# A two-FFN, one-attention block on one core: attention scores computed in the four partition quadrants of TensorE instead of over all 128 partitions

## The chip, the core and the metric

The kernel runs on one core of one Trainium2 chip. The metric is the device time of one execution in microseconds. Engines are named as in the profile: PE is TensorE's matrix multiply, PEld its weight load, DVE VectorE, ACT ScalarE, POOL GpSimd, SP SyncE (it only issues DMAs here).

## The reference

```python
x = x + 0.5 * ffn(layernorm(x))      # routed FFN: 8 experts, 2 per token, and one shared expert
x = x + attention(layernorm(x))      # 16 heads of 8 columns
x = x + 0.5 * ffn(layernorm(x))

# attention
Q = heads(x @ Wq + bq); K = heads(x @ Wk + bk); V = heads(x @ Wv + bv)
scores = einsum('bhqd,bhkd->bhqk', Q, K) / sqrt(8)
ctx = einsum('bhqk,bhkd->bhqd', softmax(scores), V)
return ctx @ Wo + bo
```

x is 8 x 512 x 128 in float32: 8 batches of 512 tokens, model width 128. The FFN's hidden width is 512. Everything has to come out at float32 accuracy, so operands are split into a high and a low part (fp32r) and three products are made of each.

## The kernel before

The program is written engine by engine, with semaphores by hand. It has five stages: routing and shared expert of the first FFN; its 23 blocks of 512 expert rows; attention; routing and part of the shared expert of the second FFN; its 23 blocks and the rest.

**Routing.** For each batch POOL issues eight indirect DMAs (`pool_scatter`, L772) that sort token rows by expert. Before the first, it waits on `pads_in`, which counts the DMAs by which SP fills a DRAM row of zeros for attention (L1286) and the empty rows of the sorted table (L1288).

**Expert blocks.** POOL makes one low part of weights per block (L786) and sends the result rows of block k-3 by four indirect DMAs (L795). In blocks 0, 1 and the last two it also clears a quarter of `k_st` by a memset (L810), and it presets `v_st` (L813, L816).

**Attention.** A head's Q and K have 8 columns, and 24 rows hold the three products of their high and low parts. Four heads make a group g (G = 4 groups, R = 4 heads). Q of a group lies in `q_st[:, g, :]`: 96 rows of the four heads one under another, then 32 rows from MAX_ROW on. K lies in `k_st[:, g, r, :]` once for each head: its own 24 rows, all others zero, so that one product over 128 partitions gives one head's scores. SP loads both from DRAM (`stack`, L1215, L1217, L1221).

The scores are made twice. `scores` (L923) makes a 128 x 512 tile with the queries on the partitions; DVE takes the negated row maxima of two tiles at a time (`maxima`, L1089). The maxima of a group are split in two parts, transposed (`nmaxT`: L968, L1119) and stored by a DMA into rows of `q_st` (L1228), against which `k_st` has ones (L1263). `scores_t` (L934) then makes the transposed tile with the maxima already taken off, ACT takes the exponential (`prob`, L1026) into a ring of 8 buffers, and `context` (L946) multiplies four of these with V in four column groups.

PSUM: two banks take the transposed tiles (ST_BANK), four take the score tiles, so two pairs (S_BANK), one the context, one everything else (MISC_BANK).

A round t has 64 steps s (`round_`). Step s issues `scores_t(t, s)`, and some of `scores` for step s + 32, half a round ahead. At s = 1, 5, 9, ... it issues `context`. At the 17 steps of the table MISC it issues one other job, such as the projections q, k, v, the transposes, and router logits of another batch. The issue order of the score tiles, and the waits that matter here, are

```python
if j % 2 == 0:                                   # scores: first tile of a pair
    wait(pe, at["s_read"], STEPS // 2 * b + j // 2 - 1)   # the pair before the last is reduced
wait(pe, at["probs"], STEPS * b + s - 1)         # scores_t: exp of step s-2 is done
for j in {0: (s - 1,), 1: (), 2: (s - 2,), 3: (s - 2, s - 1)}[s % 4]:   # round_ of PE
if s % 4 in (0, 3):                              # round_ of DVE: one reduce of a pair
```

Rounds -2 and -1 only prepare, rounds 0 to 7 make the eight batches, rounds 8 and 9 finish. Each engine takes its instructions in order, so whatever waits holds up all behind it.

Of the kernel before, what the change touches and what calls it, by code (L numbers as in the profile page):

```python
# [18 lines left out]
F32 = mybir.dt.float32  # L19
# [8 lines left out]
P = 128  # L28
# [26 lines left out]
def macaron(nc, x_in, Wq, bq, Wk, bk, Wv, bv, Wo, bo, Wg, W1, b1, W2, b2, Ws1, bs1, Ws2, bs2, out):  # L55
    BATCH, SEQ, D = x_in.shape
    E, _, F = W1.shape
    H = 16
# [31 lines left out]
    q_dram, k_dram = [[nc.dram_tensor(f"{n}_stacks_{par}", (H, HK, SEQ), F32, kind="Internal").ap()  # L90
                       for par in range(2)] for n in ("q", "k")]
    zero_dram = nc.dram_tensor("zeros", (P - R * HK, SEQ), F32, kind="Internal").ap()

    ctx = ExitStack()
    with ctx:  # L95
# [71 lines left out]

        q_st = xb
        k_st = xT[:, :, :].rearrange("p (g r) n -> p g r n", r=R)
        MAX_ROW = R * HK  # L170
# [39 lines left out]
        qk_out = sem("qk_out"); stack_const = sem("stack_const")  # L210
# [554 lines left out]
        def pool_scatter(pool, f, b, rows):  # L765
            s = rt[f]
            if f == 0 and b == 0:
                pool.wait_ge(pads_in, 32)
# [14 lines left out]
        def pool_blocks(pool, s, count):  # L783
            def w2(k, par):
                pool.wait_ge(s["w2_hi"], k + 1)
                pool.tensor_tensor(w2_lo[:, par, :, :].rearrange("p c d -> p (c d)"), w2_raw[:, par, :],  # L786
                                   w2_hi[:, par, :, :].rearrange("p c d -> p (c d)").bitcast(F32), ALU.subtract)\
                    .then_inc(s["w2_lo"], 1)

            def send(k, par, half):  # L790

                pool.wait_ge(s["rows"], 2 * (k + 1))
                alone(pool)
                for j in range(SUB):
                    pool.indirect_dma_start(ys, bass.IndirectOffsetOnAxis(ap=result_i[:, par, j:j + 1], axis=0),  # L795
                                            y_rows[:, par, j, 0:D], None).then_inc(s["stored"][par], 16)

            def body(k, par, half):
                if exists(k, count):
                    w2(k, par)  # L800
                if exists(k - 3, count):
                    send(k - 3, 1 - par, half - 2 + par)
                if s is ex[0] and isinstance(k, int) and k < count:

                    if k == 0:
                        pool.wait_ge(sh[0]["h_ps"], FC * NSH)
                    if 2 <= k < count - 2:
                        return
                    g = k if k < 2 else k - count + 4
                    pool.memset(k_st[:, g, :, :].bitcast(F32), 0.0).then_inc(at["init"], 1)  # L810

                    if g == 1:
                        pool.memset(v_st[:, :, :, :, :], 0.0).then_inc(at["init"], 1)  # L813
                    if g == 3:
                        pool.wait_ge(at["init"], 4)
# [99 lines left out]
        def pe_attention(pe):  # L915
            def scores(b, j):

                g, qt, r = j // (QT * R), j // R % QT, j % R
                if j % (QT * R) == 0:
                    pe.wait_ge(stack_in[g % 2], 16 * (R + 2) * (G // 2 * b + g // 2 + 1))  # L920
                if j % 2 == 0:
                    wait(pe, at["s_read"], STEPS // 2 * b + j // 2 - 1)
                mm = pe.matmul(bank[:, S_BANK + j % 4, :], q_st[:, g, qt * P:(qt + 1) * P], k_st[:, g, r, :],  # L923
                               start=True, stop=True)
                if j % 2:
                    mm.then_inc(at["s_ps"], 1)

            def scores_t(b, s):

                g, kt, r = s // (QT * R), s // R % QT, s % R  # L930
                if s % (QT * R) == 0:
                    pe.wait_ge(nmax_in[g % 2], 16 * (G // 2 * b + g // 2 + 1))
# [64 lines left out]
            def round_(t, par, half):  # L997
                for s in range(STEPS):
# [15 lines left out]
            pe.wait_ge(stack_const, 16 * STACK_CONSTS)  # L1014
# [5 lines left out]
        STACK_CONSTS = R  # L1020
# [62 lines left out]
        def dve_attention(dve):  # L1083
            def maxima(b, j):

                g, qt, r = j // (QT * R), j // R % QT, j % R
                dve.wait_ge(at["s_ps"], STEPS // 2 * b + j // 2 + 1)
# [15 lines left out]
            def misc(t, par, half, step):  # L1103
# [10 lines left out]
                elif what == "nmaxT":  # L1114
# [3 lines left out]
                    wait(dve, nmax_in[1 - g % 2], 16 * (G // 2 * b + (g + 1) // 2))  # L1118
# [25 lines left out]
            def round_(t, par, half):  # L1144
                for s in range(STEPS):
# [26 lines left out]
                    if s % 4 in (0, 3):  # L1172
                        j = s - 1 if s % 4 == 0 else s - 2
# [27 lines left out]
        def sp_attention(sp):  # L1201
            def stack(b, par, g):
# [7 lines left out]
                if not isinstance(b, int) or b > 0:  # L1210
                    sp.wait_ge(at["st_ps"], STEPS * (b - 1) + QT * R * (g + 1))
                    alone(sp)
                elif g >= 2:
                    sp.wait_ge(at["s_ps"], QT * R // 2 * (g - 2) + 1)
                sp.dma_start(q_st[0:MAX_ROW, g, :].bitcast(F32),  # L1215
                             q_dram[par][R * g:R * (g + 1)].rearrange("r x n -> (r x) n")).then_inc(stack_in[g % 2], 16)
                sp.dma_start(q_st[MAX_ROW:P, g, :].bitcast(F32),  # L1217
                             zero_dram)\
                  .then_inc(stack_in[g % 2], 16)
                for r in range(R):  # L1220
                    sp.dma_start(k_st[HK * r:HK * (r + 1), g, r, :].bitcast(F32), k_dram[par][R * g + r])\  # L1221
                      .then_inc(stack_in[g % 2], 16)

            def maxima(b, g):
# [3 lines left out]
                sp.dma_start(q_st[MAX_ROW:MAX_ROW + 2 * R, g, :].bitcast(F32), nmaxT[:, :].bitcast(F32))\  # L1228
                  .then_inc(nmax_in[g % 2], 16)
# [30 lines left out]
            sp.wait_ge(at["init"], G + 2)  # L1260
            for r in range(R):
                row = MAX_ROW + 2 * r
                sp.dma_start(k_st[row:row + 2, :, r, :].bitcast(F32), probs[0:2 * G, 4, :])\  # L1263
                  .then_inc(stack_const, 16)
# [4 lines left out]
        def _(sp):  # L1269
# [15 lines left out]
            sp.wait_ge(dve_const, 1)  # L1285
            sp.dma_start(zero_dram, probs[MAX_ROW:P, 0, :]).then_inc(pads_in, 16)  # L1286
# [4 lines left out]
            sp.wait_ge(pads_in, 32)  # L1291
# [64 lines left out]
        def _(act):  # L1356
# [4 lines left out]
            act.wait_ge(at["init"], G + 2)  # L1361
# [22 lines left out]
DVE_CONSTS = 10  # L1384

# [22 lines left out]
```

## Time and profile before

| | us |
|---|---|
| median of 3 runs | 1118.27 |
| the runs | 1118.27, 1114.38, 1118.54 |
| profiled execution, its own time | 1123.19 |
| its span in the trace | 1121.4 |

The profile is one execution. Its own time is 4.9 us above the median; 1.8 us of it lie outside the span. Groups of instructions are given with their busy time and the mean duration of one; the duration of a matmul includes the time in which its last results drain, in which the next one already streams, so the distance from one start to the next says more about PE than the durations do. A bracket behind a row of the timeline is the engine's idle time before it, and what ended it.

### The profile page before, as it was taken

How to read it: one execution, taken by the hardware profiler on the slowest of the kernel's cores; microseconds unless marked ns; L12 is line 12 of the kernel's file. 1: busy time of each engine (PE TensorE's matmuls, PEld its weight loads, DVE VectorE, ACT ScalarE, POOL GpSimd, SP SyncE). 2: the span in 40 equal slices, each digit the busy share in tenths (PEclk: the TensorE clock that was granted, in tenths of full speed). 3: DMA queues.
4: the chain of work that ended last, by engine and by line, in shares of the span. 5: the costliest groups of instructions: out<-in, count | busy, mean ns of one | idle time of the engine just before them, and what ended most of it. 6: DMA issues, size and time to landing. Idle time of an engine off the chain costs nothing. (4 is left out here: it accounts for less than half of the span.)

```text
span 1121.4 us, 19017 instructions
## 1 busy us (share of the span) xinstructions
PE 959.7 (86%) x4864; PEld 622.4 (55%) x4864; DVE 850.1 (76%) x1941; ACT 706.3 (63%) x1232; POOL 440.6 (39%) x443
## 2 busy tenths in 40 slices
PE   2789599999327899999999899999997579999986
PEld 2667377777213444455454545555543467777764
DVE  5867589999236778788787778878872569999868
ACT  0456478888211566666666566667665368888884
POOL 2777348888710000101302013130303616888840
PEclk9989789999756999999999899999999689999998
DMA  6113434454123213131413113131100344555325
GB/s 178 49 46 128 119 104 150 151 157 145 45 69 106 80 35 110 35 96 33 129 35 102 46 35 114 32 110 34 54 3 20 112 121 137 152 161 162 105 84 172
DMA packets 86883, 105.33 MB, mean 94 GB/s; under 512 B 14552, under 2 KB 52568, under 8 KB 86808
## 3 DMA queue, kind: packets, MB, share of 16 engines
q1 hardware_dynamic: 76824, 83.90, 25.2%
q0 software_dynamic: 9984, 20.60, 5.4%
q8 instruction: 27, 0.44, 0.2%
q14 instruction: 48, 0.39, 0.1%
HBM read 62.41 MB, written 41.45 MB: 93 GB/s over the span
## 5 line engine op out<-in xcount | busy, mean ns | idle before, releaser
L1026 ACT ACTIVATE sb_probs<-banks 128x512 f32<-128x512 f32 x512 | 289.3, 598 | 166.0 <-PE banks L934 156.4
L1089 DVE TENSOR_REDUCE sb_nmax<-banks 128x2 f32<-128x1024 f32 x256 | 305.5, 1218 | 28.6 <-PE banks L923 23.2
L934 PE MATMUL banks<-sb_xb,sb_xT 128*128 128x512 f32 x512 | 235.4, 462 | 8.3 <-ACT sb_probs L1026 6.9
L795 POOL DMA_INDIRECT expert_rows<-sb_y_rows,sb_result_i x184 | 196.8, 1070 | 50.3 <-issue 49.9
L923 PE MATMUL banks<-sb_xT,sb_xb 128*128 128x512 f32 x512 | 197.8, 426 | 20.5 <-DVE sb_nmax L1089 19.5
L706 DVE TENSOR_TENSOR sb_h_lo<-banks,sb_h_hi 128x512 fp32r<-128x512 f32 x248 | 165.4, 686 | 44.9 <-ACT sb_h_hi L409 44.2
L934 PEld LDWEIGHTS banks<-sb_xb,sb_xT 128*128 128x128 f32 x512 | 97.0, 190 | 154.5 <-ACT sb_probs L1026 137.3
L409 ACT ACTIVATE sb_h_hi<-banks 128x512 fp32r<-128x512 f32 x248 | 148.7, 599 | 13.7 <-PE banks L296 1.8
L470 POOL TENSOR_SCALAR sb_vare<-sb_mv 128x4 f32<-128x4 f32 x24 | 5.6, 232 | 354.6 <-DVE sb_mv L463 354.4
L946 PE MATMUL banks<-sb_probs,sb_v_st 128*32 128x512 f32 x1024 | 137.1, 607 | 6.1 <-ACT sb_ctx_raw L1031 3.9
L403 ACT ACTIVATE banks<-banks,sb_b_col 128x512 f32<-128x512 f32 x184 | 122.5, 666 | 30.7 <-PE banks L296 19.6
L923 PEld LDWEIGHTS banks<-sb_xT,sb_xb 128*128 128x128 f32 x512 | 100.4, 198 | 56.4 <-DVE sb_nmax L1089 35.6
L772 POOL DMA_INDIRECT sorted_rows<-sb_y_rows,sb_row_i x64 | 62.4, 976 | 97.6 <-DVE sb_row_i L541 80.4
L294 PE MATMUL banks<-sb_xb,sb_w_hi 128*128 128x512 f32 x184 | 85.7, 466 | 11.0 <-DVE sb_w_lo L690 5.5
L786 POOL TENSOR_TENSOR sb_w_lo<-sb_w_raw,sb_w_hi 128x512 fp32r<-128x512 f32 x46 | 59.8, 1300 | 57.8 <-DVE sb_w_hi L696 57.1
L295 PE MATMUL banks<-sb_xb,sb_w_hi 128*128 128x512 f32 x184 | 74.5, 405 | 0.0
L296 PE MATMUL banks<-sb_xb,sb_w_lo 128*128 128x512 f32 x184 | 74.1, 403 | 0.0
L772 POOL DMA_INDIRECT sorted_rows<-sb_xn,sb_row_i x64 | 62.8, 982 | 27.8 <-issue 17.9
L294 PE MATMUL banks<-sb_h_hi,sb_w_hi 128*128 128x512 f32 x184 | 73.2, 398 | 0.1
L296 PE MATMUL banks<-sb_h_hi,sb_w_lo 128*128 128x512 f32 x184 | 73.0, 397 | 0.0
L295 PE MATMUL banks<-sb_h_lo,sb_w_hi 128*128 128x512 f32 x184 | 72.3, 393 | 0.0
L403 ACT ACTIVATE banks<-banks,sb_bs_col 128x512 f32<-128x512 f32 x64 | 42.4, 662 | 25.4 <-PE banks L296 24.6
(169 smaller groups left out, 1536.9 us busy)
## 6 DMA issues: line engine op xcount, KB each, us to landing
sb_w_raw<-in_L_ffn_W_dram SPq DMA_DIRECT2D x92, 256.0 KB
sb_x_rows<-sorted_rows SPq DMA_DIRECT2D x46, 260.0 KB
sb_picked<-expert_rows SPq DMA_DIRECT2D x16, 512.0 KB, 4.7
sb_xb<-q_stacks SPq DMA_DIRECT2D x32, 192.0 KB
sb_xT<-k_stacks SPq DMA_DIRECT2D x128, 48.0 KB
sorted_rows<-sb_no_tokens SPq DMA_DIRECT2D x16, 260.0 KB, 2.5
q_stacks<-sb_qk_hi SPq DMA_DIRECT2D x14, 256.0 KB
k_stacks<-sb_qk_hi SPq DMA_DIRECT2D x14, 256.0 KB
```

Of the source, the lines that this page charges most:

```text
L294: pe.matmul(o, wh, xh, start=first, stop=False)
L295: pe.matmul(o, wh, xl, start=False, stop=False)
L296: return pe.matmul(o, wl, xh, start=False, stop=last)
L403: act.activation(bank[:, H_BANK + c, :], bank[:, H_BANK + c, :], ACT.Relu, bias=bias)\
L409: act.activation(h_hi[:, c, :], bank[:, H_BANK + c, :], ACT.Copy).then_inc(s["h_hi"], 1)
L706: dve.tensor_tensor(h_lo[:, c, :], bank[:, H_BANK + c, :], h_hi[:, c, :].bitcast(F32), ALU.subtract)\
L795: pool.indirect_dma_start(ys, bass.IndirectOffsetOnAxis(ap=result_i[:, par, j:j + 1], axis=0), y_rows[:, par, j, 0:D], None).then_inc(s["s ...
L923: mm = pe.matmul(bank[:, S_BANK + j % 4, :], q_st[:, g, qt * P:(qt + 1) * P], k_st[:, g, r, :], start=True, stop=True)
L934: pe.matmul(bank[:, ST_BANK + s % 2, :], k_st[:, g, r, kt * P:(kt + 1) * P], q_st[:, g, :], start=True, stop=True).then_inc(at["st_ps"], 1)
L946: mm = pe.matmul(heads(bank, r, RP)[:, CTX_BANK, :], v_st[:, par, kt, g * R + r, :], probs[:, (R * q + r) % RING, :], start=kt == 0, stop= ...
L1026: act.activation(probs[:, s % RING, :], bank[:, ST_BANK + s % 2, :], ACT.Exp).then_inc(at["probs"], 1)
L1089: dve.tensor_reduce(nmax[:, g % 2, r - 1:r + 1, qt], bank[:, slot2:slot2 + 2, :], AX.X, ALU.max, negate=True).then_inc(at["s_read"], 1)
```

## The change

Q and K of a head now lie at partition 32 r of `q_st` and `k_st` alike: 24 rows of products, then two rows for the maxima (HM = 26), then six that are not read. One copy of K per group is left. A product reads only these 24 or 26 partitions. The DRAM stacks have 32 rows per head, whose last 8 are preset once at the start by four DMAs. The zero row, the memsets of `k_st` and the four DMAs of ones are gone. The maxima go to `q_st` by four DMAs instead of one, and the stacks come by two instead of six. The order of the score tiles is another: at every odd step both tiles of a pair, s first and then s-1. Each of them now increments the semaphore. DVE reduces a pair at every odd step.

```diff
-        k_st = xT[:, :, :].rearrange("p (g r) n -> p g r n", r=R)
-        MAX_ROW = R * HK
+        k_st = xT[:, 0:G, :]
+        HM = HK + 2
...
-                if s is ex[0] and isinstance(k, int) and k < count:
...
-                    pool.memset(k_st[:, g, :, :].bitcast(F32), 0.0).then_inc(at["init"], 1)
...
+                if s is ex[0] and isinstance(k, int):
+                    if k == 1:
                         pool.memset(v_st[:, :, :, :, :], 0.0).then_inc(at["init"], 1)
...
-                if j % 2 == 0:
+                if j % 2:
                     wait(pe, at["s_read"], STEPS // 2 * b + j // 2 - 1)
-                mm = pe.matmul(bank[:, S_BANK + j % 4, :], q_st[:, g, qt * P:(qt + 1) * P], k_st[:, g, r, :],
-                               start=True, stop=True)
-                if j % 2:
-                    mm.then_inc(at["s_ps"], 1)
+                pe.matmul(bank[:, S_BANK + j % 4, :], heads(q_st, r, HK)[:, g, qt * P:(qt + 1) * P],
+                          heads(k_st, r, HK)[:, g, :], start=True, stop=True).then_inc(at["s_ps"], 1)
...
-                pe.matmul(bank[:, ST_BANK + s % 2, :], k_st[:, g, r, kt * P:(kt + 1) * P],
-                          q_st[:, g, :], start=True, stop=True).then_inc(at["st_ps"], 1)
+                pe.matmul(bank[:, ST_BANK + s % 2, :], heads(k_st, r, HM)[:, g, kt * P:(kt + 1) * P],
+                          heads(q_st, r, HM)[:, g, :], start=True, stop=True).then_inc(at["st_ps"], 1)
...
-                    for j in {0: (s - 1,), 1: (), 2: (s - 2,), 3: (s - 2, s - 1)}[s % 4]:
+                    for j in (s, s - 1) if s % 2 else ():
...
-                    if s % 4 in (0, 3):
-                        j = s - 1 if s % 4 == 0 else s - 2
+                    if s % 2:
+                        j = s
...
-                sp.dma_start(q_st[MAX_ROW:MAX_ROW + 2 * R, g, :].bitcast(F32), nmaxT[:, :].bitcast(F32))\
-                  .then_inc(nmax_in[g % 2], 16)
+                for r in range(R):
+                    sp.dma_start(q_st[RP * r + HK:RP * r + HM, g, :].bitcast(F32),
+                                 nmaxT[2 * QT * r:2 * QT * (r + 1), :].bitcast(F32)).then_inc(nmax_in[g % 2], 16)
...
-            sp.dma_start(zero_dram, probs[MAX_ROW:P, 0, :]).then_inc(pads_in, 16)
+            for par in range(2):
+                for of, value in ((q_dram, 0), (k_dram, 4)):
+                    sp.dma_start(of[par][:, HK:RP, :], probs[:, value, :]).then_inc(pads_in, 16)
```

What it moves on PE, in a round with score tiles ahead, steps 42 to 45. The line of `scores_t` is L934 before and L924 now, `scores` L923 and L915, the transpose of a context L973 and L963, `context` L946 and L936. Before:

```order
L934 MATMUL banks<-sb_xb,sb_xT 128x512 [waits probs_att]
L923 MATMUL banks<-sb_xT,sb_xb 128x512 [waits s_read_att]
L934 MATMUL banks<-sb_xb,sb_xT 128x512 [waits probs_att]
L923 MATMUL banks<-sb_xT,sb_xb 128x512
L923 MATMUL banks<-sb_xT,sb_xb 128x512 [waits s_read_att]
L973 MATMUL banks<-sb_ident,sb_ctx_raw 128x128 [waits ctx_raw_att,nmaxT_att]
L973 MATMUL banks<-sb_ident,sb_ctx_raw 128x128 x3
L934 MATMUL banks<-sb_xb,sb_xT 128x512 [waits probs_att]
L923 MATMUL banks<-sb_xT,sb_xb 128x512
L934 MATMUL banks<-sb_xb,sb_xT 128x512 [waits probs_att]
L946 MATMUL banks<-sb_probs,sb_v_st 32x512 [waits probs_att]
L946 MATMUL banks<-sb_probs,sb_v_st 32x512 x3
```

and now:

```order
L924 MATMUL banks<-sb_xb,sb_xT 128x512 [waits probs_att] x2
L915 MATMUL banks<-sb_xT,sb_xb 128x512 [waits s_read_att]
L915 MATMUL banks<-sb_xT,sb_xb 128x512
L963 MATMUL banks<-sb_ident,sb_ctx_raw 128x128 [waits ctx_raw_att,nmaxT_att]
L963 MATMUL banks<-sb_ident,sb_ctx_raw 128x128 x3
L924 MATMUL banks<-sb_xb,sb_xT 128x512 [waits probs_att] x2
L915 MATMUL banks<-sb_xT,sb_xb 128x512 [waits s_read_att]
L915 MATMUL banks<-sb_xT,sb_xb 128x512
L936 MATMUL banks<-sb_probs,sb_v_st 32x512 [waits probs_att]
L936 MATMUL banks<-sb_probs,sb_v_st 32x512 x3
```

No score tile stands between the two transposed tiles any more, and a whole pair now stands between the second one and the context.

On DVE, steps 45 to 49, where the low part of K's projection (`sb_qk_lo`) waits for ACT. Before:

```order
L1141 TENSOR_TENSOR sb_qk_lo<-banks,sb_qk_hi 128x512 [waits qk_hi_att]
L478 TENSOR_SCALAR sb_y_rows<-sb_X,sb_mv,sb_rstd 128x128
L1089 TENSOR_REDUCE sb_nmax<-banks 128x2 [waits s_ps_att]
L478 TENSOR_SCALAR sb_y_rows<-sb_X,sb_mv,sb_rstd 128x128
L1089 TENSOR_REDUCE sb_nmax<-banks 128x2 [waits s_ps_att]
```

and now:

```order
L1078 TENSOR_REDUCE sb_nmax<-banks 128x2 [waits s_ps_att]
L478 TENSOR_SCALAR sb_y_rows<-sb_X,sb_mv,sb_rstd 128x128
L1130 TENSOR_TENSOR sb_qk_lo<-banks,sb_qk_hi 128x512 [waits qk_hi_att]
L478 TENSOR_SCALAR sb_y_rows<-sb_X,sb_mv,sb_rstd 128x128
L1078 TENSOR_REDUCE sb_nmax<-banks 128x2 [waits s_ps_att]
```

One reduce has moved ahead of the wait for ACT; before, both stood behind it.

On SP, one group's stacks and maxima in a round. Before:

```order
L1215 DMA sb_xb<-q_stacks 96x512 [waits st_ps_att]
L1217 DMA sb_xb<-zeros 32x512
L1221 DMA sb_xT<-k_stacks 24x512 x4
L1228 DMA sb_xb<-sb_nmaxT 8x4x128 [waits nmaxT_att]
```

and now:

```order
L1205 DMA sb_xb<-q_stacks 128x512 [waits st_ps_att]
L1205 DMA sb_xT<-k_stacks 128x512
L1213 DMA sb_xb<-sb_nmaxT 2x4x128 [waits nmaxT_att]
L1213 DMA sb_xb<-sb_nmaxT 2x4x128 x3
```

Six loads have become two, and one store of maxima has become four.

## Rows read from the trace of the kernel before

**Rows 1.** Windows: one full round; the last round, no scores ahead. Engines' busy time.
```profile
core 0: us, PE busy (x) PEld busy (x) DVE busy (x) ACT busy (x) POOL busy (x), PEclk, DMA share, GB/s
689.63:752.38 62.75, 60.48 (x335) 32.11 (x336) 52.97 (x113) 41.88 (x77) 12.26 (x14) 1.00 0.22 65
...
809.50:860.00 50.50, 47.00 (x259) 21.61 (x263) 27.14 (x68) 35.41 (x65) 9.74 (x12) 1.00 0.04 13
```

**Rows 2.** Timeline: one plain cycle of four steps on PE, ACT, DVE.
```profile
380.30 0.50 PE L934 MATMUL banks<-sb_xb,sb_xT 128*128 128x512 f32 x1
380.64 0.40 PE L923 MATMUL banks<-sb_xT,sb_xb 128*128 128x512 f32 x1
...
380.84 1.09 ACT L1026 ACTIVATE sb_probs<-banks 128x512 f32<-128x512 f32 x2 [0.83 <-PE banks L934]
380.87 0.39 PE L934 MATMUL banks<-sb_xb,sb_xT 128*128 128x512 f32 x1
...
381.60 2.36 DVE L1089 TENSOR_REDUCE sb_nmax<-banks 128x2 f32<-128x1024 f32 x2 [0.28 <-PE banks L923]
...
382.11 0.40 PE L934 MATMUL banks<-sb_xb,sb_xT 128*128 128x512 f32 x1
...
382.44 1.06 PE L946 MATMUL banks<-sb_probs,sb_v_st 128*32 128x512 f32 x8
383.43 0.19 PEld L934 LDWEIGHTS banks<-sb_xb,sb_xT 128*128 128x128 f32 x1 [0.84 <-ACT sb_probs L1026]
383.43 0.50 PE L934 MATMUL banks<-sb_xb,sb_xT 128*128 128x512 f32 x1
383.54 0.19 PEld L923 LDWEIGHTS banks<-sb_xT,sb_xb 128*128 128x128 f32 x1
```

**Rows 3.** Timeline, PE: first and last of the 128 contexts.
```profile
368.39 1.07 PE L946 MATMUL banks<-sb_probs,sb_v_st 128*32 128x512 f32 x8
...
859.58 1.06 PE L946 MATMUL banks<-sb_probs,sb_v_st 128*32 128x512 f32 x8 [0.99 <-ACT sb_probs L1026]
```

**Rows 4.** Timeline, PE and DVE: a job between two transposed tiles; PE held by DVE.
```profile
702.59 1.05 PE L981 MATMUL banks<-sb_wo,sb_ctxT 128*128 128x128 f32 x8
...
723.64 0.50 PE L923 MATMUL banks<-sb_xT,sb_xb 128*128 128x512 f32 x1 [0.55 <-DVE sb_nmax L1089]
...
732.70 0.69 DVE L1141 TENSOR_TENSOR sb_qk_lo<-banks,sb_qk_hi 128x512 fp32r<-128x512 f32 x1 [2.22 <-ACT sb_qk_hi L1063]
...
734.83 0.49 PE L923 MATMUL banks<-sb_xT,sb_xb 128*128 128x512 f32 x1 [0.68 <-DVE sb_nmax L1089]
```

**Rows 5.** The line L923 in rounds 4 and 5 (626.9 to 752.4): who ended its waits.
```profile
  DVE sb_nmax L1089: 9.3, 16
```

**Rows 6.** Timeline, POOL: first and last scatter of the first routing.
```profile
25.45 1.23 POOL L772 DMA_INDIRECT sorted_rows<-sb_xn,sb_row_i  x1 [9.12 <-DMA sorted_rows<-sb_no_tokens]
...
113.03 0.95 POOL L772 DMA_INDIRECT sorted_rows<-sb_xn,sb_row_i  x1 [0.31 <-issue]
```

**Rows 7.** Timeline, POOL: the late memsets of k_st, and the last scatter.
```profile
282.28 1.83 POOL L810 MEMSET sb_xT<- 128x2048 f32 x1
...
290.31 1.82 POOL L810 MEMSET sb_xT<- 128x2048 f32 x1
...
306.37 0.96 POOL L795 DMA_INDIRECT expert_rows<-sb_y_rows,sb_result_i  x1 [0.30 <-issue]
```

**Rows 8.** The page's costliest groups: the context.
```profile
L946 PE MATMUL banks<-sb_probs,sb_v_st 128*32 128x512 f32 x1024 | 137.1, 607 | 6.1 <-ACT sb_ctx_raw L1031 3.9
```

**Rows 9.** The list of DMAs: the fill of the sorted table, size and time to landing.
```profile
sorted_rows<-sb_no_tokens SPq DMA_DIRECT2D x1, 1820.0 KB, 8.6
```

**Rows 10.** Windows: two microseconds in which that fill runs; last the GB/s.
```profile
19.00:21.00 2.00, 1.12 (x18) 1.00 (x15) 1.69 (x9) 0.00 (x0) 0.00 (x0) 1.00 1.04 378
```

**Rows 11.** Timeline, SP: the first stack load of attention.
```profile
333.25 0.36 SPq L1215 DMA_DIRECT2D sb_xb<-q_stacks  x1
...
334.12 1.61 SPq L1221 DMA_DIRECT2D sb_xT<-k_stacks  x4
```

**Rows 12.** Timeline, SP and PE: the first maxima's store, and the tile that needs it.
```profile
359.21 0.71 SPq L1228 DMA_DIRECT2D sb_xb<-sb_nmaxT  x1
...
364.79 0.63 PE L934 MATMUL banks<-sb_xb,sb_xT 128*128 128x512 f32 x1
```

**Rows 13.** Timeline, PE, lower clock: two starts in a row; a context.
```profile
365.22 0.62 PE L923 MATMUL banks<-sb_xT,sb_xb 128*128 128x512 f32 x1
365.65 0.96 PE L934 MATMUL banks<-sb_xb,sb_xT 128*128 128x512 f32 x2
...
626.94 1.83 PE L946 MATMUL banks<-sb_probs,sb_v_st 128*32 128x512 f32 x8
```

More of the change, by code:

```diff
@@ L88, in macaron @@
     HK = 3 * HD
-    q_dram, k_dram = [[nc.dram_tensor(f"{n}_stacks_{par}", (H, HK, SEQ), F32, kind="Internal").ap()
+    q_dram, k_dram = [[nc.dram_tensor(f"{n}_stacks_{par}", (H, RP, SEQ), F32, kind="Internal").ap()
                        for par in range(2)] for n in ("q", "k")]
-    zero_dram = nc.dram_tensor("zeros", (P - R * HK, SEQ), F32, kind="Internal").ap()
     ctx = ExitStack()
@@ L209, in macaron @@
         nmax_in = sem2("nmax_in")
-        qk_out = sem("qk_out"); stack_const = sem("stack_const")
+        qk_out = sem("qk_out")
         stack_in = sem2("stack_in")
@@ L767, in pool_scatter @@
             if f == 0 and b == 0:
-                pool.wait_ge(pads_in, 32)
+                pool.wait_ge(pads_in, 16 * PADS)
             pool.wait_ge(s["rows"], b + 1)
@@ L802, in body @@
                     send(k - 3, 1 - par, half - 2 + par)
-                if s is ex[0] and isinstance(k, int) and k < count:
[L805 to L809, printed above, removed]
-                    pool.memset(k_st[:, g, :, :].bitcast(F32), 0.0).then_inc(at["init"], 1)
-                    if g == 1:
+                if s is ex[0] and isinstance(k, int):
+                    if k == 1:
                         pool.memset(v_st[:, :, :, :, :], 0.0).then_inc(at["init"], 1)
-                    if g == 3:
-                        pool.wait_ge(at["init"], 4)
+                    if k == 2:
+                        pool.wait_ge(at["init"], 1)
                         pool.memset(v_st[:, :, :, :, HD], 1.0).then_inc(at["init"], 1)
@@ L1086, in maxima @@
                 g, qt, r = j // (QT * R), j // R % QT, j % R
-                dve.wait_ge(at["s_ps"], STEPS // 2 * b + j // 2 + 1)
+                dve.wait_ge(at["s_ps"], STEPS * b + j + 1)
                 slot2 = S_BANK + j % 4 - 1
@@ L1116, in misc @@
                     dve.wait_ge(at["nmaxT_ps"], n + 1)
-                    wait(dve, nmax_in[1 - g % 2], 16 * (G // 2 * b + (g + 1) // 2))
+                    wait(dve, nmax_in[1 - g % 2], 16 * R * (G // 2 * b + (g + 1) // 2))
                     dve.tensor_copy(nmaxT[:, :], m[0:2 * R * QT, 0:P]).then_inc(at["nmaxT"], 1)
@@ L1213, in stack @@
                 elif g >= 2:
[L1214 to L1221, printed above, removed]
+                    sp.wait_ge(at["s_ps"], QT * R * (g - 2) + 1)
+                for st, of in ((q_st, q_dram), (k_st, k_dram)):
+                    sp.dma_start(st[:, g, :].bitcast(F32), of[par][R * g:R * (g + 1)].rearrange("r x n -> (r x) n"))\
                       .then_inc(stack_in[g % 2], 16)
@@ L1259, in sp_attention @@
                 sp_pick(sp, 0, b, b)
[L1260 to L1264, printed above, removed]
             steps(sp, FIRST_ROUND, ROUNDS, LOOP[0], LOOP[1], round_)
@@ L1284, in _ @@
                 sp.dma_start(to, of, allow_slow_non_contiguous=True).then_inc(const_in, 16)
-            sp.wait_ge(dve_const, 1)
-            sp.dma_start(zero_dram, probs[MAX_ROW:P, 0, :]).then_inc(pads_in, 16)
+            sp.wait_ge(dve_const, 2)
+            for par in range(2):
+                for of, value in ((q_dram, 0), (k_dram, 4)):
+                    sp.dma_start(of[par][:, HK:RP, :], probs[:, value, :]).then_inc(pads_in, 16)
             sp.wait_ge(pool_const, POOL_CONSTS)
@@ L1290, in _ @@
               .then_inc(pads_in, 16)
-            sp.wait_ge(pads_in, 32)
+            sp.wait_ge(pads_in, 16 * PADS)
             sp_blocks(sp, ex[0], 0, NEX)
@@ L1360, in _ @@
             act.wait_ge(dve_const, DVE_CONSTS)
-            act.wait_ge(at["init"], G + 2)
+            act.wait_ge(at["init"], 2)
             act_attention(act)
@@ L1384 @@
 DVE_CONSTS = 10
+PADS = 5
 _INS = ["L0_attn_x", "L0_attn_Wq", "L0_attn_bq", "L0_attn_Wk", "L0_attn_bk", "L0_attn_Wv", "L0_attn_bv",
```

8 lines of the change are left out of this document (3 added, 5 removed).

## The prediction

> **What bounds the kernel now.** I read the busy time by windows first, then the timeline of the attention stage, then POOL's and SP's timelines at the stage's edges. In a full round [rows 1] PE is busy 60.5 of 62.75 us, DVE 53.0 and ACT 41.9; in the last round, which has no score tiles, PE is still busy 47.0 of 50.5. That share does not say that PE streams all the time. The timeline does [rows 2]: two products in a row start 0.23 us apart (380.64, 380.87), while each is shown as 0.4 us long.
>
> One cycle of four steps runs from 380.30 to 383.43, 3.13 us, and it closes over two engines. The transposed tile behind the context starts at 0; its exponential starts 0.54 later; two exponentials take 1.09; the tile that waits for the second starts at 1.81 (382.11); the context starts 0.33 behind it (382.44) and gives way to the next tile 0.99 later. 1.81 + 0.33 + 0.99 = 3.13. So in a plain cycle the path is tile, two exponentials, tile, context. The score tiles stand in gaps of it, and cost nothing.
>
> The 128 contexts lie from 368.39 to 859.58 [rows 3], 3.87 us apart on average. The 0.74 above 3.13 come from two things. Jobs of the table MISC stand between two transposed tiles, such as eight matmuls of 1.05 us together [rows 4], and delay the second exponential. And PE, in order, is held at a score tile by a reduce that is not done: 0.55 and 0.68 us in the rows shown, 9.3 us in two rounds [rows 5]. The second follows a DVE wait of 2.22 us for ACT [rows 4], with both reduces of a cycle queued behind it.
>
> Ahead of attention POOL is the path in two places. From 25.45 to 113.03 its scatters follow each other with idle times of 0.2 to 0.3 only, and the first was released by the DMA that fills the sorted table [rows 6]. From 282.28 to 306.37 its chain is as tight, and the two memsets stand in it [rows 7].
>
> **The change, part by part.**
>
> *Plain cycle: +0.23.* Two score tiles now stand between the last transposed tile and the context. The tile and the score tile behind it use the same quadrant, so they follow each other: +0.23. The other score tile uses another quadrant and another bank. The trace shows no two products in different row quadrants, so its cost is between 0 (it runs beside the first) and 0.23 (one by one). I take 0, by the nearest row: the context's matmuls lie in four column groups, eight of them start and end within 1.06 us [rows 2], and each lasts 0.61 [rows 8]. A plain cycle is then 3.36.
>
> *Cycles with a job: about -0.1 on average.* A job at an even step no longer has a score tile ahead of it, so it starts 0.23 earlier and the second tile with it; this pays for the 0.23 above. But it stands between row-quadrant and full-array products. The one change of shape that the trace shows is the context's: 0.33 instead of 0.23 ahead of it, and 0.34 instead of 0.23 between the first two tiles behind it [rows 2]. I charge 0.1 at each side. Jobs at odd steps stand behind the pair and now fit in front of the next wait for an exponential.
>
> The Trainium skill, TensorEngine Tiling (Array Packing), section Tiling Modes, Key Properties, says that a change of tiling mode drains the array. The two 0.1 us above agree with it, and by it the 17 jobs of a round would each pay twice, 3.4 us a round if nothing hid it.
>
> *DVE.* Its work is the same. The two reduces of a cycle were close together and now come at every second step; one of them no longer stands behind the wait for ACT. The pair's buffer is needed a whole cycle later, about 1.4 us after the reduce's end, where it was 0.3. I expect four fifths of the 4.7 us of stalls per round to go. DVE itself needs 53.0 us a round, so it sets a floor not far below.
>
> *A full round.* 16 x 3.36 = 53.8. To it come, by walking each job through the chain: logits 1.1, three turns 0.75, ctxT 0.6, o 0.7, v 0.45, q 0.85, k 0.8, count 0.35, rT 0.55, and 0.8 of DVE waits that stay. That is 60.75 against 62.75, -2.0. Rounds 1 to 5 are such: -10. Round 0 has fewer jobs in its first half: -0.4. Round 6 has few, and is plain in half of its cycles: +1.0. Round 7 has score tiles in its first half only: +0.5. Together -8.9. The bounds: if jobs and reduces all vanish behind the chain, 57 us a round and -29; if the pair runs one by one, 0.23 in the 120 cycles that have one, +27.6 on top.
>
> *Start: +3.0.* Four DMAs of 256 KB instead of one of 64 KB go ahead of the fill that releases POOL: 0.98 MB more. At the 378 GB/s of the busiest window [rows 10] that is 2.6; at the fill's own 1.82 MB in 8.6 us [rows 9] it is 4.6. I take 3.0, near the first, since the queue is already full there. POOL's chain has no gap that could take it up.
>
> *Memsets: -3.6.* 1.83 + 1.82 leave POOL's closing chain [rows 7]; the two early ones lay in idle time. The v_st presets move to blocks 1 and 2, where POOL waits anyway.
>
> *Filling the pipeline: -2.7.* The first stack took SP from 333.25 to 335.73 [rows 11]; two DMAs of 0.36 take 0.8, so the stores behind them start 1.7 earlier, and ACT and DVE wait for those. Rounds -2 and -1 are bound by DVE, with small waits for PE; I take 1.0 for them, between 0 and 2.
>
> *Maxima: 0.* Four stores instead of one cost SP 4 x 0.36 to 4 x 0.71 instead of 0.71 [rows 11, 12], up to 2.1 us more. The first of them is issued 5.6 us ahead of the tile that needs it [rows 12]; in a steady round it is ten steps, over 8 us. It hides, barely so the first time.
>
> Sum: -8.9 + 3.0 - 3.6 - 2.7 = -12.2. From the profiled 1123.2 this gives 1111.0. The median is 4.9 below that execution, so the forecast is 1118.3 - 12.2 = 1106.
>
> **Rivals.**
>
> *One by one (slower), chance 0.17.* If two products in different row quadrants do not overlap, the second score tile costs 0.23 in each of 120 cycles, on the path between the last tile and the context: +27.6, 1134. For it: nothing in this trace shows row quadrants side by side. Against it: the column groups of the context do overlap. It decides from a distance of about 0.1 us between the starts of a pair, where the gain of 12.2 is used up.
>
> *Weights in the same quadrant, chance 0.12.* A score tile follows a tile of its own quadrant. If its weights can only be loaded when that one has stopped streaming, a part of a load of 0.19 [rows 2] comes on the path once a cycle: 120 x 0.1 to 0.19 = 12 to 23. The time would be 1118 to 1129, about 1121. Against it: at full size the load for a score tile starts at 383.54, while the tile that began at 383.43 streams through the same rows [rows 2]. The Trainium skill, TensorE: Matmul & The Clock Gate, Part 3, The mechanism, says that weight loads overlap running matmuls only where the row group differs. The row at full size speaks against it; no row here has it for quadrants.
>
> *More is hidden, chance 0.13.* The stalls by DVE all go and the jobs fit into the room that the pairs leave: 1090.
>
> *The clock falls, chance 0.06.* Products of 26 rows may count as less activity. The granted clock is 1.00 in the last round too, with half the tiles [rows 1]; but that is with full rows. At the lower clock tiles start 0.43 apart and a context lasts 1.83 instead of 1.06 [rows 2, 13]: a plain cycle becomes about 4.8. If it held for half the stage, +90, some 1200.
>
> *Maxima late, chance 0.05.* If the four stores take 3 us more to land, the first tile of each of the 32 groups waits about 0.5: +15, 1121.
>
> **How the numbers follow.** The forecast has 0.47; its own range, from the bounds of start, fill and stalls, is 1097 to 1113. A measurement of this kernel tells apart about 0.5%, 5.6 us. Faster: 0.44 of the forecast and 0.13 = 0.57. Same: 0.03, 0.12 and 0.04 = 0.19. Slower: 0.17, 0.06 and 0.01 = 0.24. The range 1085 to 1138 leaves out the clock's case and a little at either end.
>
> **What would show it.** Right: the two score tiles of a pair start within 0.03 us of each other; a plain cycle is 3.3 to 3.4; PE's waits at score tiles for DVE in two rounds are under 3 us; POOL's first scatter is at 28 to 30 and its last before the blocks 3 later; attention's first score tile comes early against its predecessor. Wrong: starts of a pair 0.2 apart, a plain cycle of 3.6, a granted clock under 1.00 in full rounds, or a full round above 62 us.

## The result, and the profile after

The changed kernel takes 1396.05 us (median of 4, 1380.58 to 1397.81), where the kernel before, run beside it, takes 1118.4 (1114.38 to 1119.84): ratio 1.246, interval 1.236 to 1.255. Ratios here are of fast runs alone: a run more than 1.5% above the fastest of its kernel is left out of them. The forecast was 1106 and its range ended at 1138. What came is the rival with a chance of 0.06, the clock, at more than three times its price: 290 us above the forecast instead of 90.

The page of the changed kernel, busy tenths in 40 slices, and TensorE's granted clock in tenths of full speed:

```profile
PEclk9998999965555555555555555555555556999999
```

The 5s are 1.2 GHz and reach from the end of the first expert stage to the start of the second. Windows of one full round and of a piece of the last round, which answer to [rows 1]:

```profile
756.60:855.96 99.36, 96.28 (x336) 36.64 (x335) 54.34 (x113) 42.99 (x77) 12.27 (x14) 0.50 0.16 48
1050.00:1100.00 50.00, 47.22 (x158) 16.39 (x156) 22.85 (x49) 20.97 (x39) 0.00 (x0) 0.50 0.01 1
```

DVE and ACT have nearly the same busy time as before (54.3 and 43.0 against 53.0 and 41.9). PE has the same share, 97%, and the round takes 99.4 us instead of 62.8. A busy share says nothing of the speed at which PE is busy.

First and last context, for [rows 3], and a stretch of round 5 with score pairs:

```profile
369.40 1.94 PE L936 MATMUL banks<-sb_probs,sb_v_st 128*32 128x512 f32 x8
...
802.39 0.79 PE L924 MATMUL banks<-sb_xb,sb_xT 26*128 26x512 f32 x2
802.99 0.62 PE L915 MATMUL banks<-sb_xT,sb_xb 24*128 24x512 f32 x2
803.54 2.08 PE L984 MATMUL banks<-sb_xnT,sb_wq 128*128 128x512 f32 x2
...
1131.22 1.93 PE L936 MATMUL banks<-sb_probs,sb_v_st 128*32 128x512 f32 x8 [0.69 <-ACT sb_probs L1015]
```

The account closes. The span grew from 1121.4 to 1396.0, by 274.6: 1.0 up to the first context (368.39, 369.40), 270.6 between first and last (491.2, 761.8), 3.0 behind. A context lasts 1.94 instead of 1.06; two transposed tiles take 0.60 us up to the next start and two score tiles 0.55 (802.39, 802.99, 803.54), though one alone streams for 0.43 at this clock [rows 13]. So products in different quadrants do run beside each other.

PE's waits for DVE at score tiles are gone; groups by line from 420 to 1000 us, last field the idle time ahead of them:

```profile
L924 PE MATMUL banks<-sb_xb,sb_xT 26*128 26x512 f32 x376 | 216.1, 789 | 17.7 <-ACT sb_probs L1015 17.7
L915 PE MATMUL banks<-sb_xT,sb_xb 24*128 24x512 f32 x377 | 197.8, 687 | 0.0
```

Before, they were 8.1 us from 420 to 860. It takes both the order and the slowness: the new order alone, at full clock, leaves 6.0 of them in the same stretch, and the old order in quadrants, mostly at the low clock, leaves 6.8 from 420 to 1000. POOL's first scatter and its last of the expert stage, for [rows 6, 7]:

```profile
28.22 1.23 POOL L772 DMA_INDIRECT sorted_rows<-sb_xn,sb_row_i  x1 [11.76 <-DMA sorted_rows<-sb_no_tokens]
...
304.36 0.96 POOL L795 DMA_INDIRECT expert_rows<-sb_y_rows,sb_result_i  x1 [0.30 <-issue]
```

### The profile page after: what moved, and what is told of

It reads as the page before. It is cut to its first block and busy times, and to the rows that moved or that the text cites. A ratio compares the mean times of both kernels' runs of the same rounds, so it can differ in the third digit from the quotient of the medians.

```text
span 1396.0 us, 18982 instructions
## 1 busy us (share of the span) xinstructions
PE 1227.5 (88%) x4864; PEld 648.7 (46%) x4864; DVE 865.9 (62%) x1941; ACT 712.2 (51%) x1232; POOL 433.6 (31%) x439
## 5 line engine op out<-in xcount | busy, mean ns | idle before, releaser
L1078 DVE TENSOR_REDUCE sb_nmax<-banks 128x2 f32<-128x1024 f32 x256 | 312.0, 1222 | 138.2 <-PE banks L915 136.5
L924 PE MATMUL banks<-sb_xb,sb_xT 26*128 26x512 f32 x512 | 292.7, 789 | 26.5 <-ACT sb_probs L1015 26.5
L924 PEld LDWEIGHTS banks<-sb_xb,sb_xT 26*128 26x128 f32 x512 | 112.2, 283 | 348.0 <-issue 231.5
L915 PE MATMUL banks<-sb_xT,sb_xb 24*128 24x512 f32 x512 | 260.6, 692 | 15.0 <-DVE sb_nmax L1078 14.9
L936 PE MATMUL banks<-sb_probs,sb_v_st 128*32 128x512 f32 x1024 | 247.7, 1061 | 1.9 <-ACT sb_ctx_raw L1020 1.3
L915 PEld LDWEIGHTS banks<-sb_xT,sb_xb 24*128 24x128 f32 x512 | 107.2, 311 | 24.2 <-DVE sb_nmax L1078 23.5
L936 PEld LDWEIGHTS banks<-sb_probs,sb_v_st 128*32 128x32 f32 x1024 | 25.9, 140 | 83.0 <-ACT sb_probs L1015 57.9
```

The costliest lines, as they stand in the source:

```text
L915: pe.matmul(bank[:, S_BANK + j % 4, :], heads(q_st, r, HK)[:, g, qt * P:(qt + 1) * P], heads(k_st, r, HK)[:, g, :], start=True, stop=True) ...
L924: pe.matmul(bank[:, ST_BANK + s % 2, :], heads(k_st, r, HM)[:, g, kt * P:(kt + 1) * P], heads(q_st, r, HM)[:, g, :], start=True, stop=True ...
L936: mm = pe.matmul(heads(bank, r, RP)[:, CTX_BANK, :], v_st[:, par, kt, g * R + r, :], probs[:, (R * q + r) % RING, :], start=kt == 0, stop= ...
L1078: dve.tensor_reduce(nmax[:, g % 2, r - 1:r + 1, qt], bank[:, slot2:slot2 + 2, :], AX.X, ALU.max, negate=True).then_inc(at["s_read"], 1)
```

## The experiments

Three theories at first. **A**: products of 24 and 26 rows count as little activity, and the clock stays low for that. **B**: PE streams for less of the time, since pairs run side by side. **C**: the new order or the new start of the stage keeps the clock from rising. Each ratio is to the kernel before. A cycle's length is the distance between the starts of two contexts in PE's timeline.

### Rows, streaming time, order

`e1_full_rows`, both products (the transposed ones likewise):

```
-  pe.matmul(bank[:, S_BANK + j % 4, :], heads(q_st, r, HK)[:, g, ...], heads(k_st, r, HK)[:, g, :], ...)
+  pe.matmul(bank[:, S_BANK + j % 4, :], q_st[:, g, ...],               k_st[:, g, :], ...)
```

> The changed kernel, but every score and transposed score product contracts all 128 rows of the stacks instead of the 24 or 26 of one head; layout, DMAs, order and count of the products stay. It computes the sum over the four heads of a stack in place of one head's scores, so the output is another. Theory A (the clock stays at its lower level because products of 24 to 26 rows are counted as little activity): the granted clock is 1.00 again in the full rounds, a plain cycle is near 3.1 + 0.46 = 3.6 us since no pair overlaps, and the time is 1110 to 1140 us. Theory B (the clock stays low because PE's streams are shorter or have more gaps: pairs side by side leave the array idle between them): products one by one stream as long as before, so the clock is back too, 1110 to 1140; B is told from A by the next kernel. Theory C (the new order or the new start of the stage keeps the clock from rising, whatever the rows): granted clock 0.50 as before the edit, 1390 to 1450 us.

`e2_one_quadrant`: `heads(q_st, 0, HK)` and so on, quadrant 0 in place of quadrant r.

> The changed kernel, but every score and transposed score product reads quadrant 0 of its stacks, so that no two of them lie in different quadrants and none can run beside another. It computes head 0 of each stack in place of heads 1 to 3, so the output is another. PE then streams as many products one after the other as the kernel before does, with 24 or 26 rows instead of 128. Theory A (rows): the granted clock stays 0.50 through the stage and the time is no shorter than the changed kernel's: 1396 plus up to 120 pairs x 0.43 = 52, so 1390 to 1450. Theory B (time in which PE streams): the clock is 1.00, 1110 to 1150 us.

`e3_filler`: ahead of each pair

```
+  if j % 2:
+      pe.matmul(bank[:, S_BANK + j % 4, :], q_st[:, g, ...], k_st[:, g, :], start=True, stop=True)
```

> The changed kernel with one product of full size (128 rows, 256 columns) more ahead of each pair of score tiles, into the bank that the second tile of the pair then overwrites: 256 products more in all, output as before. It adds work and takes nothing away. Theory A (rows): the added full product raises the counted activity; if that is enough the granted clock goes back to 1.00 in the full rounds, and the time falls to 1120 to 1180 us in spite of more work; if one in five products is not enough the clock stays 0.50 and the time is 1396 + 120 x 0.43 = about 1450. Theory B (time in which PE streams) gives the same fall, only if gaps are what it fills. Theory C (order or start): the clock stays 0.50, about 1450.

`e4_new_order_only`, in the kernel before (PE's loop; DVE's reduces follow):

```
-  for j in {0: (s - 1,), 1: (), 2: (s - 2,), 3: (s - 2, s - 1)}[s % 4]:
+  for j in (s, s - 1) if s % 2 else ():
```

> The kernel before (stacks of 104 rows and zeros, its DMAs and memsets) with the new issue order alone: at every odd step the score tiles s and s-1 follow the transposed tile, and the reduces come at odd steps. Theories A and B: granted clock 1.00 in the full rounds, since all products have 128 rows. By the path a plain cycle is then 3.13 + 0.46 = 3.59 us, PE's waits at score tiles for DVE fall from 9.3 us in two rounds to under 3, and the time is 1118 + 20 to 28 less up to 20 of stalls: 1118 to 1146, likeliest 1130. Theory C (the order keeps the clock from rising): clock 0.50, 1390 or more.

Measured: full rows 1146.8 us (ratio 1.022, 1.016 to 1.029); one quadrant 1493.1 (1.331, 1.323 to 1.339); filler 1511.9 and 1533.5 (1.357, 1.344 to 1.371; the profiled execution, 1543.3, is left out of that); order only 1142.0 (1.017, 1.012 to 1.022). Granted clock, the page's row, of full rows, one quadrant, filler and order only:

```profile
PEclk9889799999567999999999898999999589999999
```
```profile
PEclk9888999855555555555555555555555555999999
```
```profile
PEclk9997999755555555555555555555555555899999
```
```profile
PEclk9999799999656999999899899999999589999998
```

Full rows alone bring the clock back, with the new order, the new layout and the new start all in place. That rules out C as the main cause. One quadrant for all leaves it low though nothing can run side by side. Its round (697.59 to 810.70) in a window:

```profile
697.59:810.70 113.11, 111.95 (x336) 52.92 (x335) 54.51 (x114) 42.70 (x76) 12.24 (x14) 0.52 0.15 43
```

PE is shown busy 112 of 113 us, at 0.52. So B falls. Nor are the values what counts: the k stack of the kernel before is zero outside the rows of one head, and its clock is 1.00 [rows 1]; what differs is the rows that the instruction streams. The Trainium skill, TensorE: Matmul & The Clock Gate, Part 1, What's actually happening, puts the gate down to how busy the PE has been recently; this row agrees only if busy isn't read as the profile's busy share.

Two sizes were off. One quadrant came 43 us above its range, since I had counted only one pair a cycle: neighbouring transposed tiles lie in different quadrants as well and ran beside each other in the changed kernel, and lost that too (a plain cycle is 5.57, was 4.97). The filler adds 256 products, two a cycle, and I had priced 120: 256 x 0.43 = 110, 1506; the plain cycle of 6.00 is 1.03 longer, 0.51 for each. (They have 512 columns, as all score products do; the expectation says 256.) With 2 full products beside 8 small ones a cycle the clock stays low.

### When it falls and rises, and how much it takes

`e5_middle_quadrants`: full rows where the round's number b is a constant (rounds -2 to 1, 6, 7), quadrants in the loop of rounds 2 to 5.

> The changed kernel, with full rows (128, summed over the four heads of a stack, so another output) in rounds -2 to 1, 6 and 7, and quadrants of 24 and 26 rows as in the change in rounds 2 to 5 alone. It asks whether quadrants bring a clock down that has risen, or only keep it from rising. Theory A (rows): the granted clock is 1.00 up to the start of round 2 (about 495 us), falls to 0.50 within it, a round then takes 99 us as in the changed kernel, and it is back at 1.00 in round 6; time 1147 + 4 x (99.4 - 67) = about 1275 us. Theory C (the stage only failed to raise a cold clock): it stays at 1.00 throughout, a round of quadrants takes about 61 us, and the time is 1110 to 1140.

`e11_half_a_round`: quadrants for `b == 1 and 16 <= s < 48` and the score tiles issued there, full rows elsewhere.

> The changed kernel with full rows everywhere (summed over four heads, another output) but in the middle half of round 1, where the transposed tiles of steps 16 to 47 and the score tiles issued with them keep their quadrants: some eight cycles of four steps, begun and ended away from the edges of a round. In the kernel with quadrants in rounds 2 to 5 the fall came in the same microseconds as PE's waits of 0.46 and 0.87 us at the edge of a round. Theory A (rows): here too the clock falls to 0.50 within some 10 us of the first quadrant and rises again behind the last; a cycle takes 5.2 to 7.2 us between, and the time is 1147 + 10 to 18 = about 1160. Rival D (a wait of PE brings the clock down and quadrants only keep it there): it stays 1.00 through the eight cycles, which then show what quadrants take at full clock (3.4 to 3.6 us a plain cycle), and the time is 1147.

Measured: 1272.4 and 1160.9 us, one run each, against 1275 and 1160 expected. Windows of quadrants in rounds 2 to 5, whose first is at 489.34 and whose rounds take 99.4 us:

```profile
492.00:494.00 2.00, 2.00 (x17) 1.71 (x16) 0.00 (x0) 0.62 (x2) 0.00 (x0) 1.00 0.93 332
494.00:496.00 2.00, 0.67 (x4) 0.19 (x3) 1.55 (x4) 2.00 (x4) 0.00 (x0) 0.79 0.12 47
496.00:498.00 2.00, 2.00 (x10) 0.48 (x10) 2.00 (x9) 0.04 (x1) 0.00 (x0) 0.50 0.05 12
...
888.00:890.00 2.00, 2.00 (x9) 0.20 (x8) 1.23 (x2) 0.10 (x1) 0.00 (x0) 0.50 0.42 150
890.00:892.00 2.00, 2.00 (x16) 1.86 (x13) 0.00 (x0) 0.60 (x1) 0.00 (x0) 0.72 0.00 0
892.00:894.00 2.00, 2.00 (x10) 1.27 (x9) 1.07 (x2) 1.35 (x3) 0.00 (x0) 1.00 0.00 0
```

and of half a round, first quadrant at 442.63, first full product behind the last one at 489.37:

```profile
446.00:448.00 2.00, 1.54 (x12) 0.95 (x11) 1.35 (x4) 1.09 (x4) 0.00 (x0) 1.00 0.00 0
448.00:450.00 2.00, 2.00 (x11) 0.20 (x8) 1.82 (x7) 1.08 (x3) 0.39 (x2) 0.57 0.04 8
...
490.00:492.00 2.00, 2.00 (x8) 0.83 (x10) 1.83 (x3) 1.23 (x3) 0.00 (x0) 0.50 0.87 262
492.00:494.00 2.00, 2.00 (x12) 0.67 (x4) 1.93 (x5) 0.47 (x1) 0.00 (x0) 0.83 0.00 0
```

Quadrants bring down a clock that was up; full products bring it back. That rules out that the stage only failed to raise it. Rival D, that a wait of PE brings the clock down and quadrants only keep it there, is not wholly out. In half a round too the fall came right behind a wait of PE:

```profile
447.67 0.50 PE L932 MATMUL banks<-sb_xb,sb_xT 26*128 26x512 f32 x1 [0.46 <-ACT sb_probs L1023]
447.67 0.73 PE L919 MATMUL banks<-sb_xT,sb_xb 24*128 24x512 f32 x2
448.33 1.93 PE L944 MATMUL banks<-sb_probs,sb_v_st 128*32 128x512 f32 x8
```

But waits of 0.55 and 0.68 us stand in a round of before whose clock is 1.00 throughout [rows 1, 4]. With full rows such a wait costs no clock. With 64 rows (`e8_half_rows`, below) the same two waits, 0.37 and then 0.22 us, stand in one execution at 622.60 and 626.53, where the clock stays 1.00, and at 723.57 and 727.50 and at 805.18 and 809.11, behind which it falls. There the wait does not decide. Whether quadrants of 24 and 26 rows need one to fall is open.

`e6_t_full` and `e7_s_full` make one kind of product full and leave the other in quadrants, with the edit of `e1_full_rows`. `e8_half_rows` takes `q_st[64 * (r // 2):64 * (r // 2) + 64]` and the same of k_st for both kinds. (In `e7_s_full` only the maxima that are subtracted ahead of the exponential change, so the softmax is still that of one head; its expectation says otherwise.)

> The changed kernel with full rows in the transposed products alone (summed over the four heads of a stack, another output); the score tiles stay in quadrants and their pairs can run side by side. Half of the products of 256 rows' worth of work are full again. Theory A (rows): the counted activity lies between the changed kernel's and the full one's. Four full products, four of 24 rows (two pairs side by side) and contexts with full rows a cycle: I expect the clock back at 1.00, a plain cycle of 3.1 + 0.23 = 3.36 us, pairs beside each other, and 1105 to 1130 us; if half is not enough, 0.50 and 1390 to 1450. By the path, the gain over full rows in both is 0.23 in each of 120 cycles, 28 us below 1147: 1119.

> The mirror of the last one: full rows in the score tiles (summed over four heads, another output), quadrants of 26 rows in the transposed products. Theory A (rows): as many full products as with full transposed tiles, so the same level of the clock as there; if it is 1.00 the pair no longer runs side by side, a plain cycle is 3.57 us and the time near 1147; if 0.50, 1490.

> The changed kernel with 64 rows in every score and transposed product (the half of the stacks that holds the head's quadrant, summed over its two heads, another output); the two of a pair lie in the same half, so nothing runs side by side. Against full rows (1.00) and one quadrant (0.50) in the same order it gives a third point of rows at equal streaming. Theory A (rows): either level can come, since half of the rows lies between; at 1.00 the time is near 1147, at 0.50 near 1493, and a mixture of both levels within the stage would show that half is near the border of this kernel. Theory B (time in which PE streams) has the same answer for all three, which they already do not give.

Measured: 1165.6 (ratio 1.039, 1.030 to 1.049), 1256.4 and 1361.5 us (one run each). Granted clock in this order:

```profile
PEclk9979899999556989989799797999989589999998
```
```profile
PEclk9988899995659999559589599996997569999998
```
```profile
PEclk9997999975555756579556795895565658999998
```

Half of the rows gives both levels in turn. Three rounds of it, each with a mean of its own:

```profile
648.00:756.00 108.00, 107.32 (x336) 47.46 (x334) 55.27 (x113) 42.18 (x76) 12.24 (x14) 0.53 0.16 46
756.00:838.00 82.00, 80.14 (x340) 36.32 (x342) 54.58 (x116) 42.52 (x77) 12.24 (x14) 0.77 0.20 59
568.00:648.00 80.00, 74.86 (x336) 34.16 (x334) 52.68 (x113) 42.61 (x77) 12.22 (x14) 0.84 0.20 61
```

Full transposed tiles keep it at 1.00 but for the first cycles of each round, behind a longer wait (round 4: 0.59 from 640.4 to 652, then 1.00). Full score tiles lose it for longer in some rounds (round 4: 0.80) and hardly in others (round 5: 0.99). I had expected the same level of both, and 1119 for the first. It missed for a second reason: its plain cycle is 3.53, not 3.36. The pair takes 0.43 up to the context (524.37, 524.80) where full rows take 0.55 (442.47, 443.02), which saves 0.12 and not 0.23; and the first score tile behind a full tile starts 0.41 later (521.98, 522.39) instead of 0.32 (with full rows in both: 440.57, 440.89). So next to full products most of the overlap is lost again.

### The order in quadrants, and the layout alone

`e10_old_order`: the changed kernel with the two lines of before that set PE's and DVE's order. `e9_layout_only`: the same, and full rows.

> The changed kernel with quadrants as they are and the issue order of before alone put back: score tiles one at a time in the gaps, reduces as before. Theory A (rows): the order has no part in the clock, so it stays 0.50 from the first round to the last, and the time is 1380 to 1440 us; without score pairs side by side nothing is saved on PE, but the gaps cost nothing either. Theory C (order): the clock is back at 1.00 and the time near 1110.

> The changed kernel with the issue order of before (score tiles and reduces) and full rows in all score and transposed products (summed over the four heads of a stack, another output). What is left of the change is its layout: two stack DMAs, four pad DMAs at the start, four stores of the maxima, no memsets of k_st. My prediction priced these parts at +3.0, -3.6, -2.7 and 0, together -3.3 us. Theory A: granted clock as in the kernel before, rounds of 62.8 us, time 1119 (between 1112 and 1128). Rival: full rows in the new order took 5 us longer than the order alone, so the layout costs about that much and the time is 1127.

Measured: 1314.5 us (one run), and 1126.8 (ratio 1.0065, 1.0038 to 1.0091). The page's granted clock of the old order in quadrants:

```profile
PEclk9988999995555556556565565855555558999999
```

My "no part" was wrong: it is 82 us faster than the changed kernel. A plain cycle is 4.55 instead of 4.97, and cycles with a job are 0.43 shorter as well (5.11 for 5.54, 5.83 for 6.26): one product's streaming, in 120 cycles 52 us. The rest are stretches at 1.00, such as the cycles of 3.54 in round 3 and 3.09 in round 4. It is still 196 us above the kernel before. The order moves the level for a few cycles; the rows decide over the stage.

The layout alone is slower by 7.7 us, where my terms gave -3.3. Its first context comes at 360.84 instead of 368.39, 7.5 early: better than forecast. But its 128 contexts then take 501.4 us instead of 491.2. DVE's waits from 420 to 860 us, before and in the layout alone:

```profile
DVE sb_X L759 <- DMA sb_picked<-expert_rows: 7.0, 4, 2.2
```
```profile
DVE sb_X L759 <- DMA sb_picked<-expert_rows: 14.7, 4, 4.9
```

SP's timeline in the layout alone, and PE behind it:

```profile
675.48 2.68 SPq L1213 DMA_DIRECT2D sb_xb<-sb_nmaxT  x4
...
683.93 0.49 SPq L855 DMA_DIRECT2D sb_picked<-expert_rows  x1
```
```profile
692.43 0.50 PE L915 MATMUL banks<-sb_xT,sb_xb 128*128 128x512 f32 x1 [2.77 <-DVE sb_nmax L1078]
```

The four stores of the maxima take SP 2.68 us where one took 0.69. The load of the picked rows stands behind them and the stack stores, 8.45 us behind their start where it was 5.02; the stores of the maxima are 2.0 of the 3.4 that came to it. DVE waits for the load with both reduces behind, and PE waits for a reduce. PE's waits for DVE at score tiles from 420 to 860 us are 15.4 us, 8.1 before. That the stores are the reason is read from SP's order and not tried alone.

### What the readings were worth without quadrants

`e13_memsets_and_qk_later`, in the kernel before: POOL's memsets of k_st for g = 2, 3 behind its last scatter, and in DVE's loop

```
-  if s in MISC and MISC[s][0] not in ("ctxT", "v", "xT") and present(t, *MISC[s]):
+  if s in MISC and MISC[s][0] not in ("ctxT", "v", "xT", "q", "k") and present(t, *MISC[s]):
       misc(t, par, half, s)
+  if s - 2 in MISC and MISC[s - 2][0] in ("q", "k") and present(t, *MISC[s - 2]):
+      misc(t, par, half, s - 2)
```

> The kernel before with two small edits that the readings point to, and no quadrants. First, the two memsets of k_st that stand in POOL's closing chain of the first expert stage come behind its last scatter: the first stack is loaded 27 us later, so they hide, -3.6 us. Second, DVE takes the low parts of q and k two steps later, so that it does not wait 2.0 to 2.2 us for ACT with both reduces of a cycle queued behind it: of PE's 4.7 us of waits for DVE a round a half may go, 0 to -2 a round in seven rounds, 0 to -14. Expected 1112 (1103 to 1118), ratio 0.994. Rival: DVE's wait only moves, or the jobs that wait for the low parts are late (k's follows at step 50): no gain from the second edit, 1115 to 1120, or a few us lost.

Measured: 1108.1 us, ratio 0.991 (0.989 to 0.993), faster than both kernels. The last scatter is at 303.29 instead of 306.37, the first context at 363.58, 4.8 early. PE's score tiles from 420 to 860 us, in the kernel before and here:

```profile
L923 PE MATMUL banks<-sb_xT,sb_xb 128*128 128x512 f32 x425 | 157.2, 404 | 8.4 <-DVE sb_nmax L1089 8.1
```
```profile
L927 PE MATMUL banks<-sb_xT,sb_xb 128*128 128x512 f32 x419 | 151.3, 400 | 2.7 <-DVE sb_nmax L1093 2.5
```

The 128 contexts take 484.7 us instead of 491.2. Most of the stalls that the new order was to remove go by moving two DVE instructions two steps. It is not free: PE now waits 3.5 us in this stretch, four times, for the low parts ahead of another job (L245), where it had no such wait before.

## Why the prediction was wrong

**The step that failed** is in the rival "The clock falls" and in what the forecast took as given beside it: the granted clock was kept at 1.00 on the ground that it is 1.00 in the last round with half the tiles [rows 1]. That row varies the number of full-row products, never their rows, as the text itself said; it was no evidence, and 0.06 was far too little for a condition that no row of the trace covers. The price was small as well: +90 came from plain cycles of 4.8 over half the stage. The low clock held the whole stage, and cycles with jobs grew by more than plain ones (6.26 for 3.51 and 7.21 for 4.11, against 4.97 for 3.13), so a round lost 36.6 us and the stage 270.6. That the overlap came as forecast did not help.

Step by step, at full clock where an experiment has it:

- *Plain cycle, +0.23*: held in its parts. With full rows the pair costs 0.46 (3.10 to 3.56, order only). For quadrants at 1.00 there is one cycle, at 440 us of half a round: from the last transposed tile to the context 0.66 us (443.32, 443.98), in the full-row kernel 0.89 (442.13, 443.02). At 0.50 the pair costs 0.42, one product's streaming (4.97 against 4.55 in the last cycles, which have no pair). That speaks against both rivals on the pair, the one by one and, at this clock, the weights in the same quadrant.
- *Full round, -2.0, attention -8.9*: as an estimate, the 128 contexts of the order alone take 507.4 us; less 120 x 0.23 for the overlap that is 479.8, 11.4 under before. But the first of them comes at 373.10, 4.7 late. By this estimate -8.9 was about the right size for the stage, had the clock stayed; no run shows it. What a job between quadrant products costs at full clock stays open.
- *DVE stalls, four fifths gone*: wrong, and read wrongly to begin with. The 9.3 us in two rounds [rows 5] are of the whole line, its weight loads included, which run beside other products. PE's own waits, in the same two rounds:

```profile
PEld banks L923 <- DVE sb_nmax L1089: 6.9, 12, 1.0
PE banks L923 <- DVE sb_nmax L1089: 2.4, 4, 0.7
```

  So 1.2 us a round could go and not 4.7. The order alone, at full clock, still has 2.2 in rounds 4 and 5; PE's longest, 1.72 at 702.34, stands behind DVE's wait of 3.57 for the picked rows.
- *Start, +3.0*: +2.8 (28.22 for 25.45).
- *Memsets, -3.6*: the last scatter is 2.0 earlier in spite of a start 2.8 later, so 4.8; alone, 3.1.
- *Filling, -2.7*: with start and memsets -7.5 where -3.3 was forecast, with the old order. The new one takes most of it back (first context 367.39 with full rows).
- *Maxima, 0*: by SP's order, wrong. I asked only whether the tile that needs them waits, not what stands behind four stores on SP. The layout with them costs 7.7 us.

Even at full clock hardly a gain was to be had: full rows with all parts of the change are 24.2 us above the kernel before in the same runs (1146.8, 1122.6); less 27.6 for the overlap, 3.4 below, which is no difference by the bound of half a per cent. That is an estimate from one cycle's 0.23, with nothing charged for changes between full and quadrant products; no run shows the whole stage in quadrants at 1.00.

**Open**: why the order shifts the level in quadrants for some cycles; whether the number of rows or the form of a product in a quadrant is what is counted (half of the rows giving both levels speaks for the number); whether a wait sets off the fall with 24 and 26 rows; with 64 the same waits stand before a fall and before none.

## What to carry to other kernels

Cutting a product's contraction rows saved TensorE no time by itself here (one product streams for 0.43 us at the low clock with 26 rows as with 128), and cost it half its clock: look at the granted clock first after any such change, and try it on a few rounds before rewriting a layout for it. A condition that no row of the trace covers needs a price for the whole stage and a real chance. When one DMA becomes four, ask what stands behind them on the queue, not only who waits for them. When you add up an engine's waits for a line, keep weight loads and products apart.

## What the runs showed that I had not expected

TensorE at 1.2 GHz for 760 us with PE shown busy 97% of the time, and 112 of 113 us in one quadrant. With 64 rows, rounds of the same instructions that take 80 or 108 us in one execution (means 0.84 and 0.53). A product of 24 rows starts 0.41 us behind a full one, 0.09 more than a full one does. The same pair of waits of PE goes before a fall of the clock twice in one execution, and once not.
